# Taking out 21 products of zeros between the patch embedding and the experts of a vision tower

### What is the reference?

```python
h = patch_embed(x)               # ln over 768, @ W_proj, ln, class token, positions
h = h + attn0(ln(h))             # q, k, v, gates; attn = square(relu(q k^T)) with l2-normed q, k, v;
                                 # tanh_norm(attn v) * tanh(silu(gates)); @ Wout (1024 -> 256)
h = h + moe(ln(h))               # softmax router, top 4 of 16 experts + 2 shared,
                                 # gelu(x @ up) * gate, @ down (256 -> 128 -> 256)
h = h + attn1(ln(h))             # causal softmax attention, 16 heads of 64, @ Wo + bo
h = h + int8_linear(ln(h))       # rows and weights quantised, 256 -> 256
```

### What was edited?

Four of the six calls of `keep_clock` are taken out: 10 + 5 + 2 + 4 = 21 of the 42 products. The claims of the banks stay, since `turn` and `turn_columns` make them too.

```diff
             filled(last, "embed")
-            keep_clock(10, "turn", 0)
             turn(0)
             wait_read(pe, "turn", 0)
             dense(0, w_qk, "w_qk", "qk0")
...
-            keep_clock(5, "mix_t", 0)
             turn_mix(0)
-            keep_clock(2, "mix_t", 1)
             for k in range(KI):
                 if k == KI // 2 - 1:
...
             filled(last, "out", 0)
-            keep_clock(4, "turn", 1)
             turn(1)
             acc = start_rows(h, "ffn")
```

### What does the profiler show before the change?

The page is one execution under the profiler, slowest core; times in us unless marked ns, Lnnn a source line. Parts: engine busy times, 40 slices in busy tenths (PEclk is TensorE's granted clock), DMA queues, the critical chain, the costliest instruction groups (busy, mean ns, idle before and its releaser), DMA issues.

```text
span 92.3 us, 1157 instructions; the slowest of 8 cores (87.6 to 92.3 us)
## 1 busy us (share of the span) xinstructions
PE 83.0 (90%) x384; PEld 43.2 (47%) x384; DVE 40.8 (44%) x139; ACT 32.0 (35%) x71; POOL 14.2 (15%) x27
## 2 busy tenths in 40 slices
PE   4968999399999999999899999998999999999830
PEld 1314564134248386445433477765334846566210
DVE  1066016506854338942564374006031499600860
ACT  5004000125476048610147461265116286630010
POOL 7120012300771705300200000002000002000300
PEclk9999999999995559999999999999999999999999
DMA  1978999999999999999891000000000000000001
GB/s 14 224 194 274 301 341 332 330 285 331 349 336 344 301 298 253 353 384 334 291 304 82 4 0 7 0 0 0 0 0 0 0 0 0 0 7 0 0 0 36
DMA packets 4715, 14.55 MB, mean 158 GB/s; under 512 B 605, under 2 KB 1150, under 8 KB 4454
## 3 DMA queue, kind: packets, MB, share of 16 engines
q1 hardware_dynamic: 4372, 14.12, 48.8%
q10 hardware_dynamic: 338, 0.37, 1.4%
HBM read 14.40 MB, written 0.08 MB: 157 GB/s over the span
## 4 chain that ended last, share of the span: by engine, by line
PE 73%; DVE 12%; DMA 4%; ACT 3%; POOL 3%; issue 2%; POOLq 0%; DVEq 0%
PE bank L285 29%; PE bank L424 8%; PE bank L343 5%; PE bank L293 5%; PE bank L376 4%; PE bank L489 4%; DMA patch<-patches_dram 4%; PE bank L397 4%; DVE partial L718 3%; PE bank L365 3%; PE bank L307 2%; PE bank L479 1%; DVE mean_var L720 1%; POOL rstd L1022 1%; PE bank L315 1%
## 5 line engine op out<-in xcount | busy, mean ns | idle before, releaser
L315 PE MATMUL bank<-warm 128*128 128x512 bf16 x42 | 12.4, 444 | 1.3 <-POOL warm L1011 1.3
L424 PE MATMUL bank<-down_weights,act_t 128*74 128x256 f32 x36 | 8.4, 379 | 0.0
L718 DVE BATCH_NORM_STATS2 partial<-bank 74x6 f32<-74x256 f32 x4 | 1.7, 428 | 14.8 <-PE bank L424 6.1
L285 PE MATMUL bank<-up_weights,centred_t 128*74 128x512 f32 (+1 forms) x20 | 8.1, 551 | 0.0
L1022 POOL TENSOR_TENSOR rstd<-var_eps,minus_half 74x1 f32<-74x1 f32 x5 | 2.8, 562 | 33.1 <-DVE var_eps L722 33.1
L315 PEld LDWEIGHTS bank<-warm 128*128 128x128 bf16 x42 | 4.5, 109 | 7.1 <-issue 2.5
L424 PEld LDWEIGHTS bank<-down_weights,act_t 128*74 128x74 f32 x36 | 4.9, 145 | 2.0
L285 PE MATMUL bank<-gate_weights,centred_t 128*74 128x256 f32 (+1 forms) x12 | 5.5, 608 | 0.0
L531 ACT ACTIVATE centred_t<-bank 128x148 f32<-128x148 f32 x3 | 0.9, 294 | 12.5 <-PE bank L275 12.5
L343 PE MATMUL bank<-patch_weights,patch_z 128*74 128x256 f32 x12 | 5.0, 604 | 0.0
L1040 POOL TENSOR_TENSOR o_root<-o_sq,minus_half 74x4 f32<-74x4 f32 x4 | 4.0, 1003 | 6.5 <-DVE o_sq L812 6.5
(11 more groups left out here) (161 smaller groups left out, 133.3 us busy)
## 6 DMA issues: line engine op xcount, KB each, us to landing
down_weights<-w_down_dram SPq DMA_DIRECT2D x3, 768.0 KB, 13.9
out_weights<-w_out_dram SPq DMA_DIRECT2D x2, 1024.0 KB, 18.8
up_weights<-w_up_dram SPq DMA_DIRECT2D x4, 512.0 KB, 17.6
value_weights<-w_val_dram SPq DMA_DIRECT2D x2, 512.0 KB, 12.4
gate_weights<-w_gate_dram SPq DMA_DIRECT2D x2, 512.0 KB, 14.2
q_weights<-w_q_dram SPq DMA_DIRECT2D x2, 512.0 KB, 17.9
k_weights<-w_k_dram SPq DMA_DIRECT2D x2, 512.0 KB, 18.7
v_weights<-w_v_dram SPq DMA_DIRECT2D x2, 512.0 KB, 20.4
```

The source lines that it names most:

```text
L285: last = pe.matmul(b[0:ROWS, 0:cols], x_t[n][:, k, :], weights[:, k, :], start=(k == 0), stop=(k == KD - 1))
L315: pe.matmul(b[:, :], warm[:, 0:128], warm[:, :], start=True, stop=True)
L424: last = pe.matmul(acc, act_t[:, e, :], w_down[:, e, :], start=False, stop=(e == EXPERTS - 1))
L718: last = dve.bn_stats(partial[n][0:rows.shape[0], i, :], rows[:, i * w:(i + 1) * w])
```

### How long did it take before?

| | |
|---|---|
| time of the kernel | 93.93 us (93.77 to 94.09) |
| profiled execution: its time, its longest span | 94.06 us, 92.3 us (core 3) |
| spans of cores 0 to 7 | 87.8, 89.1, 91.9, 92.3, 87.6, 91.0, 89.0, 87.6 us |
| granted clock, mean of cores 0 to 7 | 0.977, 0.962, 0.944, 0.963, 0.975, 0.935, 0.976, 0.976 |
| busy on core 3: PE, DVE, ACT, POOL | 83.0, 40.8, 32.0, 14.2 us |
| products of zeros on core 3 | 42, 12.4 us |
| granted clock on core 3, 27.8 to 31.2 and 31.2 to 34.6 us | 0.50, 0.55 |

### Faster or slower?

Slower: a run takes 2.8% more time than it did.

| | before | after |
|---|---|---|
| time of the kernel | 94.01 us (median of 10) | 96.95 us (median of 11) |
| ratio, after to before | | 1.028, 95% interval 1.021 to 1.035 |
| profiled execution: longest span | 92.3 us (core 3) | 95.4 us (core 7) |
| spans of cores 0 to 7 | as in front | 93.2, 95.0, 88.8, 94.3, 89.3, 93.8, 93.9, 95.4 us |
| granted clock, mean of cores 0 to 7 | as in front | 0.908, 0.928, 0.976, 0.909, 0.958, 0.895, 0.895, 0.879 |

The kernel became 2.8% slower. The ratio rests on the fast executions alone, since in some, of this kernel as of others here, cores of one die show a lower mean granted clock (near 0.8 in those over 100 us), so it is not the quotient of the two medians. The profiled execution after the change took 97.21 us, a little more than the median.

What follows compares the result with a forecast made beforehand. The prediction took the chain of waits, almost wholly through TensorE, and its granted clock to set the time: 93.9 - 0.2 + 1.4 + 0.6 x 1.4 = 95.9, so 96.0 us, range 93.6 to 98.2.

Steps and rivals of the forecast that it cites:

- first fall: After the embedding, without the ten products: TensorE's clock falls to 1.2 GHz on all or nearly all cores, costing 1.4 us.
- fall at 28 to 35 us: Low clock the slowest cores already had at 28 to 35 us: expected to stay on at least one core; no term.
- What the zeros hold on the chain: At the three hand-offs: removing the 21 products gives back at most 0.1 to 0.2 us, from the five before mix transposes.
- the way to the other side: Early fall shifts or replaces the one at 28 to 35 us; kernel ends at 93.5 us or a little below.
- second fall: Before the experts, without the four: idle grows 1.03 us, clock falls at the up products; 1.4 us, weighted 0.6.

### Why was the prediction right, and which of its steps missed?

The forecast was 96.0 us, slower, with 93.6 to 98.2 as its range; the kernel took 96.95 us against 94.01, a ratio of 1.028 (1.021 to 1.035). The mechanism and the way were right. That the sum came within 1 us is partly luck: it added 2.0 us where 2.9 were measured, with a first fall priced too low and a second one in the wrong place, and nothing for the fall at 28 to 35 us, which was 1.64 us shorter on the slowest core.

**The main cause.** TensorE's granted clock falls to its lower level, 1.2 GHz, in the gap after the embedding that ten products of zeros had filled, and the query, key and value products behind it run at half speed. On the slowest core after the change they took 8.32 us, against 5.47 at the full clock: 2.85 us. All eight cores show this fall with the change, two did before. With these ten products alone left out the kernel took 95.87 us (96.17 with one run of 107 us counted), against 94.86 for the kernel before and 94.03 and 94.35 with the seven or the four others alone left out, all on one chip and all by the runs under 100 us. With the ten kept in their place but 32 columns wide, busy for 0.41 us instead of 2.32, seven cores fell and it took 95.80 us: their busy time counts, not their place in the order.

**"What the zeros hold on the chain is small, 0.1 to 0.2 us."** Right, and in the end it was nothing. From the end of the embedding product to the next transposes there were 3.25 us before and 3.26 after, from the end of the output product to the next transposes 1.30 both times, and from the residual product to the first mix transposes 1.59 before and 1.80 after. In the last of these VectorE finished the mix at 39.72 us and the transposes began at 39.82; TensorE stands idle for 1.20 us of the wait now.

**"A first fall on all or nearly all cores, at 1.4 us."** Right on where and on how many; the price was too low. It was taken from the spans of two cores of the kernel before, 89.0 us (core 6, with the fall) and 87.6 (core 7, without it). But core 7 had a low stretch of its own earlier, during the embedding product, as its window shows (granted clock 0.64). And core 6 was 0.25 us ahead when the query-key products began. The window is core 7's; the query-key products of core 6, then of core 7, follow:

```profile
7.40:10.80 3.40, 3.38 (x11) 1.90 (x12) 0.87 (x3) 1.01 (x3) 0.29 (x1) 0.64 0.99 292
16.51 3.55 PE L285 MATMUL bank<-qk_weights,centred_t 128*74 128x512 f32 x4 [0.38 <-ACT centred_t L531]
16.76 1.94 PE L285 MATMUL bank<-qk_weights,centred_t 128*74 128x512 f32 x4 [0.38 <-ACT centred_t L531]
```

From these starts to the end of the span core 6 took 1.6 us longer, which is what its query-key products lost alone (3.55 against 1.94 us). After the change the same fall cost 1.7 us on the core that came off best (core 2, 7.15 us for query, key and value products instead of 5.47) and 2.85 us on the slowest:

```profile
16.25 3.61 PE L285 MATMUL bank<-qk_weights,centred_t 128*74 128x512 f32 x4 [0.38 <-ACT centred_t L527]
...
23.40 0.29 PE L299 MATMUL bank<-masks_b,ident_b 74*74 74x296 bf16 x1
```

The row that should have been used is the duration of the products behind the gap, at both levels, and a fall can last through more of them than it did on core 6.

**"The fall at 28 to 35 us stays on at least one core."** Right: six of eight cores had one there after the change, three before. It was shorter on the slowest core, 7.31 us for mix and gates instead of 8.95, which is 1.64 us less. The prediction had named this as the way to the other side: the early fall shifts or replaces this one. That the early fall is what shortened it is not shown, for with the seven products alone left out, and no early fall on any core, mix and gates took 7.29 us on one of the slowest cores. Either way it paid back only a part.

**"A second fall, before the experts, at the up products."** One more fall did come on the slowest core, in another place. With the whole change no core fell at the up products; five fell one gap earlier, where the seven products around the mix transposes had stood, and the output product paid 1.2 us. The prediction took the seven for free because they had held nothing on the chain. With the ten and the four left out and the seven kept, the fall does come at the up products, 8.76 us instead of 7.07, and the kernel took 97.77 us; with the ten and the seven left out and the four kept it took 96.90, about as with all 21 left out; the kernel before took 93.93 beside the two. The idle time before the experts grew by 0.86 us (0.45 to 1.31 us), not by the 1.03 of the prediction. So past the ten, either gap alone is enough for one more fall on the slowest cores, and filling only one of the two earned nothing that these runs can show.

**The parts do not add.** With the seven alone or the four alone left out the kernel took no longer than the kernel before on that chip (94.03 and 94.35 us against 94.86), although the clock fell at the output product on five cores in the one and at the up products on four cores in the other. The time is that of the slowest of eight cores, and a further fall costs only where it comes on top of the others of a core that is, or so becomes, the slowest. In the executions under 100 us the slowest core stood at the lower level for 10.9 us on average with the kernel before (the 12 executions beside the experiments) and 18.8 us after the change (11), worked out as 2 x (1 - mean granted clock) x span; a fit over all cores of the executions after gives 0.37 us of span for each microsecond at the lower level. The difference of 7.9 us would be 2.9 us by that estimate, and the kernel lost 2.9.

**Different times on different cores.** All cores run the same program, yet after the change core 4 stood at 0.50 of the clock from 14.2 to 17.6 us, while core 7 had 0.98 there and 0.53 in the stretch behind it, and core 2 had one low stretch after 14 us where core 7 had three. Core 4:

```profile
14.20:17.60 3.40, 1.49 (x4) 0.67 (x5) 1.52 (x6) 0.29 (x1) 0.85 (x2) 0.50 1.01 353
```

A mean between 0.50 and 1.00 is a change of level inside a stretch. The Trainium skill, in "TensorE: Matmul & The Clock Gate", Part 1, says that the gate knows two levels only and that its monitor is free-running, so that it does not begin anew with a kernel. The trace agrees as far as the two levels go: the levels recorded on all cores of all eight profiled executions are 0.50 and 1.00 alone. The scatter between cores fits the second, but no run here shows the monitor itself.

**Open.** Why the falls at 28 to 35 us come on some cores and not on others, with the same products on each, was not settled; 2 to 6 of 8 cores had one, in no order that the six experiments explain. The share of the ten products in the whole loss is between 1.0 and 1.8 us, as the kernels on that chip scattered. The full change was not run there, and the ten alone were not left out on the chip on which two groups were left out together.

### What carries over to other kernels?

Read products of zeros in two columns: what they hold on the chain of waits, here nothing, and what the products behind the gap cost at the lower clock, here 3.69 us instead of 1.94 for the first four alone. Take the price from the duration of the work that follows each gap, not from the spans of two cores, and look for a fall at the next unfilled gap when one gap alone is filled again. With eight cores the slowest one counts, so leaving one gap unfilled may show nothing by itself and still cost in company.

### What did the hardware show that was not expected?

The clock fell after gaps that are quite short, and not on every core that had them. With the four left out TensorE was idle for 1.31 us before the transposes on all eight cores; on four of them the clock then fell and the up products took 8.76 us, on the other four they took 7.07. It also fell without a gap: on core 3 of the kernel before TensorE's timeline shows no idle time from 18.3 us to 27.3, and there the clock fell, behind the score products.

In the kernel before, cores 2 and 6 fell after the embedding although the ten products stood there. They had done the embedding product in 2.78 us, where core 3 took 5.01, so their ten products were over early, and TensorE waited on for VectorE, which on core 2 sat idle for the embedding's parameters to land until 11.93 us. These lines of core 2 before the change show it:

```profile
7.95 2.78 PE L343 MATMUL bank<-patch_weights,patch_z 128*74 128x256 f32 x12
11.93 0.42 DVE L755 TENSOR_TENSOR embed_add<-embed_par 74x256 f32<-74x256 f32 x1 [3.59 <-DMA embed_par<-embed_par_dram]
15.48 0.35 PE L275 MATMUL bank<-feature_par,centred 74*128 74x74 f32 x2 [2.58 <-DVE centred L728]
```

The same holds over the three profiled kernels that keep the ten at full width, 24 cores in all: the six that fell there idled for 1.32 to 2.58 us behind the ten, the eighteen others for 1.09 us or less. The number of cores that fell there, two in the kernel before, none with the seven left out and four with the four left out, goes with it. It is no threshold: with the ten 32 columns wide one core idled for 3.17 us and kept its clock. So 2.32 us of zeros are too few for a core that comes early, which is a cost of the kernel before that no run here tried to remove.
